# Expert weights split into three tensors of 2048 columns, each piece loaded by three transfers instead of one

**Profiler page.** One profiled execution on the slowest core, in us unless ns is written; L12 is line 12 of the kernel. 1 busy time (PEld: TensorE's weight loads), 2 busy tenths in 40 slices (PEclk: granted clock), 3 DMA queues, 4 the chain that ended last, 5 costly groups with the idle time before them and its releaser, 6 DMA issues.

```text
span 2474.4 us, 39734 instructions; the slowest of 8 cores (2426.7 to 2474.4 us)
## 1 busy us (share of the span) xinstructions
PE 2090.3 (84%) x12721; PEld 1203.8 (49%) x12899; DVE 941.7 (38%) x2006; ACT 993.2 (40%) x1967; POOL 548.3 (22%) x645
## 2 busy tenths in 40 slices
PE   3479889988798888989898889898988899897791
PEld 3345445644464446544564446444644465443340
DVE  6723342233314342434233422443143424342187
ACT  5823444343424453444334443444244534443000
POOL 0022212222312222222212222222222222222100
PEclk9689999999999999999999999999999999999896
DMA  9989999999999999999989999999899999999999
GB/s 289 195 153 177 178 177 182 171 184 172 176 176 166 182 172 184 174 177 171 185 160 182 177 175 177 165 179 179 167 170 181 183 179 165 177 184 212 276 279 337
DMA packets 107927, 466.63 MB, mean 189 GB/s; under 512 B 49744, under 2 KB 52432, under 8 KB 78160
## 3 DMA queue, kind: packets, MB, share of 16 engines
q0 software_dynamic: 92304, 386.20, 88.3%
q1 hardware_dynamic: 10544, 64.00, 7.9%
q10 hardware_dynamic: 4880, 13.88, 1.4%
HBM read 1371.56 MB, written 82.31 MB: 588 GB/s over the span
## 4 chain that ended last, share of the span: by engine, by line
PE 55%; DMA 26%; DVE 6%; ACT 5%; issue 4%; DVEq 2%; ACTq 1%; POOL 0%; SPq 0%; POOLq 0%
PE PM L564 19%; DMA ring<-wall 19%; PE PA L486 11%; PE PM L586 10%; PE PA L454 8%; DMA y4b<-y_scr 3%; DMA wend<-watt 2%; DMA xstage<-x_tiles 2%; PE PM L543 1%; DVE resid L1116 1%; ACT sl L697 1%; PE PA L519 1%; PE PA L504 1%; PE PA L506 1%; DMA ring<-wall,widx 1%
## 5 line engine op out<-in xcount | busy, mean ns | idle before, releaser
L564 PE MATMUL PM<-ring,xT 128*128 128x384 bf16 x4096 | 726.9, 332 | 66.6 <-DMA ring<-wall 55.4
L564 PEld LDWEIGHTS PM<-ring,xT 128*128 128x128 bf16 x4096 | 403.0, 99 | 345.9 <-issue 91.9
L586 PE MATMUL PM<-ring,hT 128*128 128x512 bf16 x1466 | 378.0, 409 | 76.2 <-DVE hT L1192 33.0
L1216 POOL DMA_INDIRECT ring<-wall,widx x192 | 197.1, 1026 | 771.3 <-PE PM L564 384.1
L486 PE MATMUL PA<-xnT,wring 128*128 128x512 bf16 x1506 | 343.9, 379 | 1.9 <-ACT q_sb L666 0.3
L695 ACT ACTIVATE sl<-gs 128x192 f32<-128x192 f32 x256 | 92.9, 363 | 588.7 <-DVE gs L1082 588.7
L586 PEld LDWEIGHTS PM<-ring,hT 128*128 128x128 bf16 x1536 | 155.2, 104 | 262.7 <-issue 123.9
L1082 DVE TENSOR_SCALAR gs<-PM 128x192 f32<-128x192 f32 x256 | 91.3, 356 | 436.3 <-PE PM L564 434.6
L1089 DVE TENSOR_TENSOR gs<-gs,sl 128x192 f32<-128x192 f32 x256 | 91.7, 358 | 418.3 <-ACT sl L699 418.3
L1210 POOL DMA_DIRECT2D ring<-wall x190 | 107.4, 565 | 625.9 <-PE PM L586 293.7
L454 PE MATMUL PA<-wring,xnT 128*128 128x256 bf16 x2048 | 238.1, 275 | 4.4 <-DMA wring<-watt 4.4
(11 more groups left out here) (151 smaller groups left out, 1975.5 us busy)
## 6 DMA issues: line engine op xcount, KB each, us to landing
ring<-wall POOLq DMA_DIRECT2D x190, 1536.0 KB, 19.0
y4b<-y_scr SPq DMA_DIRECT2D x15, 2048.0 KB, 19.4
wring<-watt POOLq DMA_DIRECT2D x56, 512.0 KB, 13.6
xstage<-x_tiles SPq DMA_DIRECT2D x16, 1024.0 KB, 25.5
resid<-x_tiles SPq DMA_DIRECT2D x1, 8192.0 KB, 52.4
out<-resid ACTq DMA_DIRECT2D x15, 512.0 KB, 18.4
xn_scr<-xn_tmp ACTq DMA_DIRECT2D x8, 512.0 KB, 19.1
wend<-watt POOLq DMA_DIRECT2D x8, 512.0 KB, 37.1
```

The lines of the kernel that those rows point to most:

```text
L564: mm = tensor.matmul(out=PM[bank][:, 0:384], lhsT=xT[b % 2][:, k * P:(k + 1) * P], rhs=buf[:, k * 384:(k + 1) * 384], start=(k == 0), stop ...
L586: mm = tensor.matmul(out=PM[bank][:], lhsT=hT[:, j * P:(j + 1) * P], rhs=buf[:, j * 1024 + c * 512: j * 1024 + (c + 1) * 512], start=(j == ...
L1216: gpsimd.indirect_dma_start(out=ring[n % NR][:], out_offset=None, in_=wall_d[:], in_offset=bass.IndirectOffsetOnAxis(ap=widx[:, i * 33 + e ...
```

**Timings so far.**

| | before |
|---|---|
| time, median of 3 runs (lowest, highest) | 2650.81 us (2478.66, 2670.21) |
| the profiled execution's own time | 2475.91 us |
| its span, slowest core (all eight cores) | 2474.4 us (2426.7 to 2474.4) |
| TensorE matmul busy | 2090.3 us, 84% |
| VectorE, ScalarE busy | 941.7 us (38%), 993.2 us (40%) |
| GpSimd busy | 548.3 us, 22% |
| mean granted TensorE clock, slowest core | 0.946 |
| DMA packets of the core | 107,927, 466.63 MB |

**Reference program.**

```python
xn = _layernorm(x, axis=-1)                       # x is 4 x 2048 x 2048
x = x + _L0_attn_ref(xn, W_qkv, W_o) + _L0_ffn_ref(xn, gate, gate_up_proj, down_proj)
...
top_k_weights, top_k_indices = jax.lax.top_k(softmax(x @ gate), 4)
gate_up = jnp.einsum('TD,EDF->TEF', x, gate_up_proj)      # 32 experts, 2048 -> 2 x 768
g, u = jnp.split(gate_up, 2, axis=-1)
next_states = jnp.einsum('TEF,EFD->TED', u * jax.nn.silu(g), down_proj)   # 768 -> 2048
next_states = (next_states * router_weights[..., None]).sum(axis=1)
```

**Modification.** The host cuts the pieces by columns into three tensors. Each direct load and each indirect load becomes three, on the same semaphore, and the waits count 48 instead of 16. The order in which the rows of a piece lie in memory changes too: partitions 4g to 4g+3 now come from rows g, 32+g, 64+g and 96+g, where before partitions 8a to 8a+7 came from rows a, 16+a and so on.

```diff
+PC = PW // 3
...
-    wall_d = nc.dram_tensor("wall", [NE * NPC * P, PW], F32, kind="ExternalInput")
+    wall_d = [nc.dram_tensor(f"wall{c}", [NE * NPC * P, PC], F32, kind="ExternalInput") for c in range(3)]
...
-            tensor.wait_ge(rx_in[n % NR], 16 * (n // NR + 1))
+            tensor.wait_ge(rx_in[n % NR], 48 * (n // NR + 1))
         else:
-            tensor.wait_ge(r_in[n % NR], 16 * (n // NR + 1))
+            tensor.wait_ge(r_in[n % NR], 48 * (n // NR + 1))
...
     def load_piece(gpsimd, n):
         e, i = n // NPC, n % NPC
-        if e == NE - 1 and i >= 4:
-            gpsimd.indirect_dma_start(
-                out=ring[n % NR][:], out_offset=None, in_=wall_d[:],
-                in_offset=bass.IndirectOffsetOnAxis(ap=widx[:, i * 33 + NE:i * 33 + NE + 1], axis=0),
-                bounds_check=bound[NE * NPC * P], oob_is_err=False).then_inc(r_in[n % NR], 16)
-        else:
-            gpsimd.dma_start(out=ring[n % NR][:],
-                             in_=wall_d[n * P:(n + 1) * P, :].rearrange("(b a) f -> a b f", a=16)
-                             ).then_inc(r_in[n % NR], 16)
+        for c in range(3):
+            third = ring[n % NR][:, c * PC:(c + 1) * PC]
+            if e == NE - 1 and i >= 4:
+                gpsimd.indirect_dma_start(
+                    out=third, out_offset=None, in_=wall_d[c][:],
+                    in_offset=bass.IndirectOffsetOnAxis(ap=widx[:, i * 33 + NE:i * 33 + NE + 1], axis=0),
+                    bounds_check=bound[NE * NPC * P], oob_is_err=False).then_inc(r_in[n % NR], 16)
+            else:
+                gpsimd.dma_start(out=third, in_=wall_d[c][n * P:(n + 1) * P, :].rearrange("(y g) f -> g y f", g=32)
+                                 ).then_inc(r_in[n % NR], 16)
 
     def load_other(gpsimd, n):
         e, i = n // NPC, n % NPC
-        gpsimd.indirect_dma_start(
-            out=ring[n % NR][:], out_offset=None, in_=wall_d[:],
-            in_offset=bass.IndirectOffsetOnAxis(ap=widx[:, i * 33 + e:i * 33 + e + 1], axis=0),
-            bounds_check=bound[NE * NPC * P], oob_is_err=False).then_inc(rx_in[n % NR], 16)
+        for c in range(3):
+            gpsimd.indirect_dma_start(
+                out=ring[n % NR][:, c * PC:(c + 1) * PC], out_offset=None, in_=wall_d[c][:],
+                in_offset=bass.IndirectOffsetOnAxis(ap=widx[:, i * 33 + e:i * 33 + e + 1], axis=0),
+                bounds_check=bound[NE * NPC * P], oob_is_err=False).then_inc(rx_in[n % NR], 16)
...
-ROW_OF = np.array([(p % 8) * 16 + p // 8 for p in range(P)])
+ROW_OF = np.array([(p % 4) * 32 + p // 4 for p in range(P)])
```

More of the change, by code:

```diff
@@ L1331, in run_sync @@
         last = NE * NPC - 3
-        sync.wait_ge(r_in[last % NR], 16 * (last // NR + 1))
+        sync.wait_ge(r_in[last % NR], 48 * (last // NR + 1))
         sync.wait_ge(at_st[0], 16 * (H - KEEP))
@@ L1405, in _expert_pieces @@
     pieces[:, 4:, ROW_OF] = d
-    return pieces.reshape(NE * NPC * P, PW)
+    pieces = pieces.reshape(NE * NPC * P, PW)
+    return [np.ascontiguousarray(pieces[:, c * PC:(c + 1) * PC]) for c in range(3)]
 def _attention_pieces(wqkv, wo):
@@ L1453, in make_in_maps @@
         in_maps.append(dict(
-            x_tiles=np.ascontiguousarray(xs[blocks]), watt=watt, gate=gate, wall=wall, rtc=rtc, routec=routec,
+            x_tiles=np.ascontiguousarray(xs[blocks]), watt=watt, gate=gate, wall0=wall[0], wall1=wall[1], wall2=wall[2], rtc=rtc, routec=routec,
             rope=rope[par], maskm=masks[par], constb=constb, fconst=fconst))
```

**Forecast.** The prediction took TensorE and the DMA queue as nearly level through the long middle. It added 85 us for small packets and 5 us for later gathers and scatters to 2,475 us, giving 2,565 us, range 2,420 to 2,720 us.

**Outcome.** Run time went up by 2.5%.

| | before | changed |
|---|---|---|
| executions timed, in us | 2477.32, 2478.66, 2650.81, 2670.21 | 2529.03, 2540.02, 2555.65, 2682.63 |
| ratio, 95% interval | | 1.025 [1.0221, 1.028] |
| span of the profiled run, slowest core | 2474.4 us | 2538.5 us |
| mean of the eight cores' spans | 2458 us | 2502 us |
| GpSimd busy | 548.3 us | 1160.4 us |

What follows compares the result with a forecast made beforehand.

Steps and rivals of the forecast that it cites:

- TensorE and the DMA queue are nearly level, and a slower load has no bound such as the 76 us: Long middle: queue busy 96.5%, TensorE's ring waits 76 us; a faster load could return about that, a slower one has no bound.
- The small packets cost up to 70 ns each; a third of that, 85 us in all: DMA queue: added small packets cost up to 25 us in 200; a third taken, 8 us, about 85 us over 2,150 us.
- The bytes stay the same; data packets a third of the size take their place: DMA queue, 200 us window: bytes unchanged, tripled loads add 4,608 data packets of a third of the size, 8,280 packets before.
- GpSimd gets 609 us more, but it idles longer than that: perhaps 5 us: GpSimd's load issue: 609 us more work fits its longer idle time; later gathers and scatters cost perhaps 5 us.
- The other side: short rows flow faster, for 2,395 us: DMA engines: 8,192-byte rows flow faster than 24,576, the 76 us of ring waits go, 2,395 us; faster by over 2%: 0.23.
- The sum: Whole kernel: 85 us for small packets and 5 us for later gathers and scatters, added to 2,475 us, give 2,565 us.

**Why the prediction was wrong in its size and right in its direction.**

The main cause of the loss: each piece of expert weights comes into its buffer later, on two accounts that act on the same interval. GpSimd issues three transfers where it issued one, each about as long as the one was. And the DMA engines need longer for rows of 8,192 bytes than for rows of 24,576: the larger packets of the queue took 2,191 us an engine instead of 2,141. Each was tried by itself. Clears of a spare tile on GpSimd ahead of the unchanged transfers, 627 us in all and with no packet added, made the kernel 1.32% slower; short rows, in one transfer, made it 1.30% slower. In both, TensorE's waits for the direct loads grew from 61.5 us to 90.1 and 93.1 us (means of the eight cores), which is all of its added idle time.

Both trials gave more than the change does, so they show that each of the two costs time and not how much of the loss is whose. The direct loads were held back by 1.7 us, where in the changed kernel the last third leaves 1.1 us after the first; the larger packets took 104 us more, where the change has 50. By kind of load the loss does divide: on one chip, the split of the direct loads alone cost about 0.8%, that of the indirect loads alone 0.94%, and both together, with the old order of rows, 1.87%.

In the changed kernel itself the account is in part open. Of TensorE's 30 us of added idle time, waits for direct loads are 3 us and waits for skipped loads 9 us, the latter in the last expert; the rest stands in waits for which the profile names nothing and in the attention's matmuls. What ends those is not known.

Point by point.

"TensorE and the DMA queue are nearly level, and a slower load has no bound such as the 76 us." Right as far as it was tried: with short rows alone or GpSimd's time alone, loads that came later made the kernel slower by 1.3%, and TensorE's waits for them grew by 29 to 32 us. In the changed kernel these waits grew on some cores (from 75.8 to 97.5 us on core 4) and shrank on others (from 44.9 to 21.3 us on core 1, its slowest).

"The small packets cost up to 70 ns each; a third of that, 85 us in all." This step failed in its size. The packets of 4 bytes took 10.5 to 10.8 ns each, so 61,440 more of them are 39 us of an engine, and splitting the indirect loads alone, which adds 55,296 of them and two thirds of the issue time as well, cost 0.94% (23 us). GpSimd's time ahead of the indirect loads alone cost 0.63% (16 us, on another chip), so some 8 us are left for the packets, within the intervals, instead of 85. The Trainium skill, "DMA: Bandwidth & Descriptors", section "Measured (HBM→SBUF, 128 partitions, SWDGE, issued from GpSimd)", puts the floor of a load of 4 KB at a minimum of 64 packets of about 10.5 ns each. The trace's 10.5 to 10.8 ns are near that, though the page divides a transfer's whole time by its packets; with hardly a queue, in the run with a drain ahead of each load, the mean was 9.3 ns. A packet's price was readable before: the trace records each packet's duration, and dividing a window's leftover by the number of small packets put a part of the large ones' time on them.

"The bytes stay the same; data packets a third of the size take their place." The forecast gave these no term of their own. In the changed kernel all packets of the queue took 90 us of an engine more than before (2,263 against 2,173 us, means of the cores): 39 us are small packets and 50 us the larger ones.

"GpSimd gets 609 us more, but it idles longer than that: perhaps 5 us." The amount was right (612 us); the conclusion was the step that failed outright. About the same time, added to the kernel before with no packet, cost 1.32%, that is 33 us. GpSimd's idle time ended mostly when TensorE finished with a buffer. From that moment the buffer is empty and its next load can start, so whatever GpSimd does first is added to the way from "buffer free" to "weights landed". In the changed kernel the three issues stand in a row in that place, as GpSimd's timeline on core 4 shows:

```profile
1005.80 1.00 POOL L1219 DMA_INDIRECT ring<-wall,widx  x1 [1.34 <-PE PM L587]
1007.11 0.99 POOL L1219 DMA_INDIRECT ring<-wall,widx  x1 [0.30 <-issue]
1008.41 0.99 POOL L1219 DMA_INDIRECT ring<-wall,widx  x1 [0.30 <-issue]
1009.70 1.01 POOL L1236 DMA_INDIRECT y_scr<-yb,tabS  x1 [0.30 <-issue]
```

What took 1.0 us takes 3.6, the scatter of the results behind it starts 2.6 us later, and so does what follows in the fixed order, up to the next idle time of GpSimd.

"The other side: short rows flow faster, for 2,395 us." It did not come; short rows were slower.

The sum was 90 us and the loss 62 us on the first chip and about 36 us on the second. The term for small packets was far too large (85 us), the one for GpSimd's time too small (5 us), and the one for the slower rows was missing; they partly made up for each other. That the predicted 2,565 us is near the measured 2,529 to 2,556 us is therefore luck. The two trials also don't add: 1.32% and 1.30% alone, 1.45% for the whole change on their chip. One reading is that each gave more than the change does. Another is that in the changed kernel the first third of a piece departs at once and flows while GpSimd issues the next two, whereas the clears held back the whole piece; both were argued, not tried. That the loss differs by chip, with the changed kernel's times equal and those of the kernel before 15 us apart, stays unexplained.

**What to carry to other kernels.**

Idle time on an issuing engine is slack only if nothing waits for what it issues next: look at what ends its idle time, and if that is "the buffer is free", the issue time is on the buffer's way round and is paid in part. A transfer of 128 rows issued by GpSimd cost 0.6 us (direct) or 1.0 us plus 0.3 us between (indirect), with rows of 24,576 bytes as with rows of 8,192, so a split into three has to bring more than that, and a transfer that as a rule writes nothing is paid three times too. Before pricing small packets, take their duration from packet records, and let the larger ones carry the rest. And look at more than one core before naming a wait as the loss: here core 4 alone would have told another story than the mean of the eight.

**What the hardware showed unexpectedly.**

- A drain on GpSimd behind a direct load kept it for 9.4 us where the 18 clears after it took 0.66 us; the piece of that load landed 10.4 us after its issue. With one such drain ahead of each load the kernel took 3,638 us (median). What the drain waits for was not tried.
- An indirect transfer whose 128 rows are all out of bounds still sends a packet of 4 bytes for each (splitting 192 such loads in three added 55,296 packets, 384 x 128 for rows and 384 x 16 for semaphores), 10.8 ns on average in the kernel before, and it landed 13.3 us after its issue there between 1000 and 1200 us.
- A single direct transfer with three rows per partition took GpSimd 783 ns to issue, against 565 ns with one row per partition. Three transfers of one row took 3 x 599 ns.
- The packets of 12,288 written bytes took 1,176 ns in the kernel before and 1,006 ns in the run with the drains, where the queue had packets under way for 52.4% of the span instead of 88.3% (core 0 for the packets, the slowest core for the shares). What makes them quicker there was not tried.
